# First edge stage of a graph network: row numbers straight from the payload, other release of the payload buffers, two additions set apart

## The diff under test

`take` and the copy into it go: GpSimd waits for the payload itself and reads the row numbers in it. The six columns for `meta_rows` are copied by VectorE into a small buffer (`lean`) and stored from there, three steps after the load. A payload buffer is loaded anew when its copy, ScalarE's products and VectorE's products of the old step are done, where it waited for TensorE and the store. Two 256-wide products of VectorE become one of 512. In VectorE's body both block numbers are read first; the first addition of step s-4 comes ahead of the copy and the scalar products of step s-3, the second one behind these and ahead of the other products.

```diff
--- before.py
+++ after.py
@@ -502,13 +502,13 @@
 def edge_layer0(nc, g, table, pay_rows, meta_rows, acc):
 
     STEPS = NTS // QUAD
-    RING = 4
+    RING, LAG = 4, 3
     EXT = D + 2 * CV
     with Phase(nc, "e0") as ph:
         two = range(2)
         iota_i, iota = ph.sb("iota_i", [P, P], I32), ph.sb("iota", [P, P])
         pay = [ph.sb(f"pay{k}", [P, QUAD, PAY]) for k in range(RING)]
-        take = [ph.sb(f"take{k}", [P, QUAD], I32) for k in range(RING)]
+        lean = [ph.sb(f"lean{k}", [P, QUAD, META]) for k in range(RING)]
         rows = [ph.sb(f"rows{k}", [P, QUAD, EXT]) for k in range(RING)]
         feat = [ph.sb(f"feat{k}", [P, QUAD, AGG0 + CS]) for k in two]
         same = [ph.sb(f"same{k}", [P, QUAD, P]) for k in two]
@@ -517,9 +517,9 @@
         sums = [[ph.ps(f"sums{k}{q}") for q in range(PER)] for k in two]
         row_in, = g.pool_dmas["e0"]
         pay_in, meta_out = ph.sems_of("pay_in", RING), ph.sems_of("meta_out", RING)
-        (consts, cleared, take_set, ext_set, same_set, scalars_set, along_set, sides_set, dots_set, cross_set, feats, sv_set, sums_ps,
+        (consts, cleared, lean_set, ext_set, same_set, scalars_set, along_set, sides_set, dots_set, cross_set, feats, sv_set, sums_ps,
          added) = (ph.sem(n) for n in (
-             "consts", "cleared", "take_set", "ext_set", "same_set", "scalars_set", "along_set", "sides_set", "dots_set", "cross_set",
+             "consts", "cleared", "lean_set", "ext_set", "same_set", "scalars_set", "along_set", "sides_set", "dots_set", "cross_set",
              "feats", "sv_set", "sums_ps", "added"))
         SV, CR, DOT, S0, V2, T1 = 0, 192, 288, 320, 384, AGG0
         LO, TO, SH = WNUM, WNUM + 1, WNUM + META
@@ -538,14 +538,16 @@
                 def step(s):
                     if s.exists():
                         if s.reuses(RING):
-                            sp.wait_ge(meta_out[s.j], s.dma(1))
-                            sp.wait_ge(sums_ps, s.count(PER * (1 - RING), PER))
+                            sp.wait_ge(lean_set, s.count(1 - RING))
+                            sp.wait_ge(sv_set, s.count(1 - RING))
+                            sp.wait_ge(feats, s.count(1 - RING))
                         sp.dma_start(pay[s.j][:, :, :], rows_of[:, bass.ds(s.t() * QUAD, QUAD), :]).then_inc(pay_in[s.j], 16)
-                    t = s.back(1)
+                    t = s.back(LAG)
                     if t.exists():
-                        sp.wait_ge(pay_in[t.j], t.dma())
-                        sp.dma_start(meta_of[:, bass.ds(t.t() * QUAD, QUAD), :], pay[t.j][:, :, LO:LO + META]).then_inc(meta_out[t.j], 16)
-                run_steps(sp, step, 1, RING, STEPS, [(PER * RING, PER * (j + 1 - RING)) for j in range(RING)] + [(16, 16 * c) for c in (-1, 0, 1)])
+                        sp.wait_ge(lean_set, t.count(1))
+                        sp.dma_start(meta_of[:, bass.ds(t.t() * QUAD, QUAD), :].rearrange("p t w -> p (t w)"),
+                                     lean[t.j][:, :, :].rearrange("p t w -> p (t w)")).then_inc(meta_out[t.j], 16)
+                run_steps(sp, step, LAG, RING, STEPS, [(RING, c) for c in range(-RING, RING + 1)])
                 for k in range(RING):
                     sp.wait_ge(meta_out[k], 16 * (STEPS // RING))
 
@@ -557,14 +559,14 @@
                     if not t.exists():
                         return
                     pool.wait_ge(consts, 1)
-                    pool.wait_ge(take_set, t.count(1))
+                    pool.wait_ge(pay_in[t.j], t.dma())
                     if t.reuses(RING):
                         pool.wait_ge(feats, t.count(1 - RING))
                         pool.wait_ge(ext_set, t.count(1 - RING))
                     for q in range(QUAD):
                         pool.indirect_dma_start(out=rows[t.j][:, q, 0:D], out_offset=None, in_=table,
-                                                in_offset=bass.IndirectOffsetOnAxis(ap=take[t.j][:, q:q + 1], axis=0)).then_inc(row_in[t.j], 16)
-                run_steps(pool, step, 0, RING, STEPS, [(RING, c) for c in range(1 - RING, RING + 1)])
+                                                in_offset=bass.IndirectOffsetOnAxis(ap=pay[t.j][:, q, TO:TO + 1].bitcast(I32), axis=0)).then_inc(row_in[t.j], 16)
+                run_steps(pool, step, 0, RING, STEPS, [(RING, c) for c in range(1 - RING, RING + 1)] + [(16, 16)])
 
             @block.tensor
             def _(pe):
@@ -609,20 +611,35 @@
                 dve.tensor_copy(iota[:, :], iota_i[:, :]).then_inc(cleared, 1)
                 dve.wait_ge(cleared, 2)
 
-                def indices(t):
+                def pack(t):
+                    dve.wait_ge(pay_in[t.j], t.dma())
                     if t.reuses(RING):
-                        dve.wait_ge(row_in[t.j], t.value(16 * QUAD, 16 * QUAD * t.off))
-                    dve.wait_ge(pay_in[t.j], t.dma())
-                    dve.tensor_copy(take[t.j][:, :].unsqueeze(2), pay[t.j][:, :, TO:TO + 1].bitcast(I32)).then_inc(take_set, 1)
-
-                def products(t):
+                        dve.wait_ge(meta_out[t.j], t.dma(1))
+                    dve.tensor_copy(lean[t.j][:, :, :], pay[t.j][:, :, LO:LO + META]).then_inc(lean_set, 1)
+
+                def place(t, k):
+                    number = dve.value_load(g.blk[0:1, bass.ds(t.t() * PER + k, 1)], min_val=0, max_val=BLOCKS - 1)
+                    return acc[:, bass.ds(number * AGG0, AGG0)]
+
+                def add(t, k, at):
+                    dve.wait_ge(sums_ps, t.count(k + 1, PER))
+                    if k or t.reuses(1):
+                        dve.wait_ge(added, t.count(k, PER))
+                    dve.tensor_tensor(at, at, sums[t.j % 2][k][:, 0:AGG0], ALU.add).then_inc(added, 1)
+
+                def scalars(t):
                     b, r, f, w = t.j % 2, rows[t.j], feat[t.j % 2], pay[t.j]
                     dve.wait_ge(row_in[t.j], landed(t))
                     if t.reuses(2):
                         dve.wait_ge(sums_ps, t.count(-PER, PER))
                         dve.wait_ge(sv_set, t.count(-1))
-                    dve.tensor_tensor(f[:, :, T1:T1 + CS], w[:, :, CS:2 * CS], r[:, :, 0:CS], ALU.mult).then_inc(scalars_set, 1)
-                    dve.tensor_tensor(f[:, :, S0:S0 + CS], w[:, :, 0:CS], r[:, :, 0:CS], ALU.mult)
+                    first = f[:, :, S0:S0 + CS]
+                    dve.tensor_tensor(bass.AP(first.tensor, first.offset, [first.ap[0], first.ap[1], [T1 - S0, 2], [1, CS]]),
+                                      w[:, :, 0:2 * CS].rearrange("p q (k m) -> p q k m", k=2),
+                                      bcast(r[:, :, 0:CS].unsqueeze(2), (P, QUAD, 2, CS)), ALU.mult).then_inc(scalars_set, 1)
+
+                def products(t):
+                    b, r, f, w = t.j % 2, rows[t.j], feat[t.j % 2], pay[t.j]
                     dve.tensor_tensor(same[b][:, :, :], bcast(iota[:, :].unsqueeze(1), (P, QUAD, P)),
                                       bcast(w[:, :, LO:LO + 1], (P, QUAD, P)), ALU.is_equal).then_inc(same_set, 1)
                     if t.reuses(1):
@@ -650,21 +667,17 @@
                                       bcast(w[:, :, 2 * CS + 2 * CV:WNUM].unsqueeze(2), (P, QUAD, 3, CV)), ALU.mult).then_inc(feats, 1)
 
                 def step(s):
-                    t = s.back(1)
+                    t, old = s.back(3), s.back(4)
+                    at = [place(old, k) for k in range(PER)] if old.exists() else ()
+                    if old.exists():
+                        add(old, 0, at[0])
                     if t.exists():
-                        indices(t)
-                    t = s.back(3)
+                        pack(t)
+                        scalars(t)
+                    if old.exists():
+                        add(old, 1, at[1])
                     if t.exists():
                         products(t)
-                    t = s.back(4)
-                    if t.exists():
-                        for k in range(PER):
-                            number = dve.value_load(g.blk[0:1, bass.ds(t.t() * PER + k, 1)], min_val=0, max_val=BLOCKS - 1)
-                            at = acc[:, bass.ds(number * AGG0, AGG0)]
-                            dve.wait_ge(sums_ps, t.count(k + 1, PER))
-                            if k or t.reuses(1):
-                                dve.wait_ge(added, t.count(k, PER))
-                            dve.tensor_tensor(at, at, sums[t.j % 2][k][:, 0:AGG0], ALU.add).then_inc(added, 1)
                 run_steps(dve, step, 4, RING, STEPS, peel=2)
```

## What the kernel has to compute

```python
w0, w1, w2, w3, w4 = jnp.split(w, [64, 128, 160, 192], axis=-1)
xs = s[dst]
xv = v[dst]
out0a = w0 * xs
out0b = w3 * (jnp.einsum('emi,ei->em', xv, sh1) * INV_SQRT3)
out1a = (w1 * xs)[:, :, None] * sh1[:, None, :]
out1b = w2[:, :, None] * xv
out1c = w4[:, :, None] * (jnp.cross(xv, sh1[:, None, :]) * INV_SQRT2)
tp = jnp.concatenate([out0a, out0b, out1a.reshape(E, -1), out1b.reshape(E, -1), out1c.reshape(E, -1)], axis=-1)
agg = jax.ops.segment_sum(tp, src, num_segments=N) / DENOM
```

## Baseline

| what | before |
|---|---|
| time, median of 3 (lowest to highest) | 22161.85 us (22158.01 to 22174.27) |
| profiled execution, its own time | 22145.37 us |
| span in the profile | 22143.8 us |
| first edge stage (2940 to 6220 us), 432 steps | 3280 us, 7.59 us for a step |
| busy in it: VectorE, GpSimd, TensorE, ScalarE | 2705.24, 1933.84, 1963.60, 1420.04 us |
| granted TensorE clock in its slices | 0.79 to 0.82 of full speed |
| DMA share in its slices | 0.55 to 0.61 |
| VectorE, one each: addition L667, one-hot L626, 384-wide product, 256-wide product, copy L616 | 654, 684, 549, 422, 166 ns |
| payload load, issue to landing, median | 4.0 us |

### Profiler output for the unedited kernel

One profiled execution on the slowest core, in us unless ns is written; L12 is line 12 of the kernel. 1 busy time (PEld: TensorE's weight loads), 2 busy tenths in 40 slices (PEclk: granted clock), 3 DMA queues, 4 the chain that ended last, 5 costly groups with the idle time before them and its releaser, 6 DMA issues. The chain is left out here.

```text
span 22143.8 us, 398365 instructions
## 1 busy us (share of the span) xinstructions
PE 16949.7 (77%) x95690; PEld 12712.1 (57%) x95690; DVE 17159.7 (77%) x40394; ACT 10311.8 (47%) x31430; POOL 12822.7 (58%) x13097
## 2 busy tenths in 40 slices
PE   1366656656569999999999999457777996777899
PEld 1122222222247888888888888345556885555688
DVE  8433378888858888888889998877777887777788
ACT  0133334444427777777777777223333223333322
POOL 2677765566636767666667777257773006777300
PEclk7677778888889999999999999689999999999999
DMA  1366655555574444444444444432222002222200
GB/s 39 108 172 172 172 119 110 109 109 109 108 223 121 122 122 122 122 120 123 123 122 124 123 123 123 119 78 61 61 61 36 6 6 61 61 61 61 31 6 6
DMA packets 1798610, 2131.88 MB, mean 96 GB/s; under 512 B 621200, under 2 KB 1473328, under 8 KB 1797904
## 3 DMA queue, kind: packets, MB, share of 16 engines
q0 software_dynamic: 567456, 1314.26, 22.7%
q1 hardware_dynamic: 1231088, 816.86, 14.9%
HBM read 1518.49 MB, written 611.44 MB: 96 GB/s over the span
## 5 line engine op out<-in xcount | busy, mean ns | idle before, releaser
L1576 PE MATMUL e_sums<-e_feat,e_same 128*128 128x272 f32 x13824 | 3449.0, 404 | 1351.0 <-ACT e_feat L1597 1231.8
L1558 POOL DMA_INDIRECT e_rows<-x,e_take x3456 | 3613.8, 1046 | 1121.7 <-issue 1048.3
L1576 PEld LDWEIGHTS e_sums<-e_feat,e_same 128*128 128x128 f32 x13824 | 2597.1, 193 | 2202.6 <-issue 1590.2
L581 PE MATMUL e_sums<-e_feat,e_same 128*128 128x480 f32 x3456 | 1963.6, 724 | 1366.8 <-DVE e_feat L649 1366.8
L565 POOL DMA_INDIRECT e_rows<-table,e_take x1728 | 1933.8, 1119 | 1353.2 <-issue 1307.7
L1152 ACT ACTIVATE e_m<-e_th,e_yt 128x64 f32<-128x64 f32 x6480 | 2301.0, 426 | 0.0
L581 PEld LDWEIGHTS e_sums<-e_feat,e_same 128*128 128x128 f32 x3456 | 802.6, 244 | 2527.4 <-issue 2424.5
L1014 POOL DMA_INDIRECT e_srow<-src_table,e_at x1620 | 1612.8, 996 | 926.4 <-issue 918.2
L1025 POOL DMA_INDIRECT comb<-e_crow,e_at x1620 | 1670.2, 1031 | 803.1 <-issue 529.3
L600 ACT ACTIVATE e_feat<-e_feat,e_pay 128x64 f32<-128x64 f32 x5184 | 1284.7, 334 | 1816.6 <-DVE e_feat L624 1755.0
L709 POOL TENSOR_TENSOR n_stats<-n_stats,n_power 128x1 f32<-128x1 f32 x250 | 145.4, 581 | 3416.4 <-DVE n_stats L694 3329.3
(11 more groups left out here) (311 smaller groups left out, 44471.0 us busy)
## 6 DMA issues: line engine op xcount, KB each, us to landing
e_pay<-pay_rows SPq DMA_DIRECT2D x432, 470.0 KB, 4.0
order_keys<-key_row SPq DMA_DIRECT2D x810, 128.0 KB
e_keys<-key_row SPq DMA_DIRECT2D x810, 128.0 KB, 3.3
comb<-n_comb SPq DMA_DIRECT2D x600, 164.0 KB, 2.0
e_rows<-x,e_take POOLq DMA_INDIRECT x3456, 2.6
order_feat<-in_attr_T SPq DMA_DIRECT2D x810, 64.0 KB, 3.8
e_basis<-in_attr_T SPq DMA_DIRECT2D x1620, 32.0 KB
e_comps<-in_attr_T SPq DMA_DIRECT2D x1620, 32.0 KB
```

Of the source, the lines that this page charges most:

```text
L581: ins = pe.matmul(sums[b][q // G][:, 0:AGG0], same[b][:, q, :], feat[b][:, q, 0:AGG0], start=q % G == 0, stop=q % G == G - 1)
L1558: pool.indirect_dma_start(out=rows[t.j][:, q, :], out_offset=None, in_=x, in_offset=bass.IndirectOffsetOnAxis(ap=take[t.j][:, q:q + 1], ax ...
L1576: ins = pe.matmul(sums[b][q // G][:, 512 * h:512 * h + HALF], same[b][:, q, :], feat[b][:, q, h * HALF:(h + 1) * HALF], start=q % G == 0, ...
```

## On the chip

Run time went up by 5.2%.

The changed kernel takes 23307.18 us (median of 8, 23292.76 to 23318.74) against 22159.93 us (median of 8) for the kernel before on the same chip: ratio 1.0517, 95% interval 1.0506 to 1.0529. It is 1147 us slower. All of that is in the stage that was changed. From the start of its first addition to that of its last the stage took 2957.5 to 6219.7 us before, 3262 us, and now takes 2954.6 to 7369.2 us, 4415 us. That is 1152 us more.

A forecast was written before the change was run, and what follows sets the result against it. VectorE and TensorE taking turns were to bound the stage: 5.5 + 0.65 + 4.2 + 0.2, given as 10.5 us a step, times 432 about 4540 us against 3280, 1250 us more. Forecast 23400 us, range 22700 to 23850 us.

The forecast's parts named there:

- What sets the pace: Changed stage: VectorE and TensorE take turns, the first addition asking for sums TensorE has only just begun; 1250 us more.
- The way out that the prediction named: Head of VectorE's body: reading two block numbers lasts until sums are ready; about 21800 us; chance of faster 0.04.
- The sum: One step of the changed stage: four terms in turn, given as 10.5 us, times 432 about 4540 us against 3280.
- passes: TensorE's eight matmul passes of a step, counted from VectorE's last product: some 5.5 us.
- one-hot to last product: VectorE's stretch of work in a step while TensorE has no passes to do: 4.2 us.
- handovers: Gaps in a step where VectorE and TensorE pass work to each other: about 0.2 us.
- the payload waits: VectorE waiting for the payload in the kernel before: 255.5 us in all, said to go with the change.
- the gap between the additions: VectorE's wait between a step's two additions in the kernel before: 138.9 us, said to go with the change.
- The clock's share: TensorE's eight passes: the slow length, some 5.5 us, holds; with 3.48 us throughout, 8.5 us a step and 22570 us.
- The rule used for it: TensorE's passes: 3.48 us after 1.85 us idle, 5.32 and 6.40 us after 5.47 and 4.19 us idle.
- What the rest of the change gains: The stage without the additions' move: earlier payload, additions apart and merged scalar product save some 350 to 400 us.
- GpSimd has slack: GpSimd, payload and gathers in the changed stage: they have slack in a step of 10 us.

## Afterwards

### Why the prediction was right

**What sets the pace: right.** The prediction said that the additions, put at the head of VectorE's body, would ask for sums that TensorE has only just begun, so that the two engines take turns. This is the main cause of the measured outcome, 1147 us more. VectorE's waits for the sums went from 4.6 us to 1775.8 us, at 863 of 864 additions. On a second chip, where the kernel before took 22052.53 us, it took 23268.67 us with the additions alone moved and all else as it was, and the changed kernel with its additions alone put back behind the products took 21808.49 us. The way out that the prediction named, that the two reads of block numbers at the head would last until the sums are ready, failed by size: where the sums are ready VectorE idles 1.17 us there, and in a step of the changed kernel it waits 3.57 us for them.

**The sum: right, with two small terms off.** Forecast were 5.5 us of passes, 0.65 us for the second addition, 4.2 us from one-hot to last product and 0.2 us of handovers, 10.5 us. Measured were 5.18, 0.57, 4.24 and 0.27 us, 10.26 us. The passes were sized too high by 0.3 us: 5.5 us is what the slow groups of the kernel before lasted on average (4.99 to 6.40 us, mean 5.47 us, for the eight between 5300 and 5420 us), and there the clock fell and came back at a different point of each. In the changed kernel nearly every group is alike (5.18 us), with four to five passes at the lower level and the rest at the full one. Over 432 steps 0.24 us is 104 us, and the forecast of 23400 us was 93 us over the 23307.18 us measured. Two slips stand in the working. The four terms add up to 10.55 us, not 10.5, which would have made the forecast about 23440 us. And VectorE was said to work 6.9 us of each step of the kernel before: its own rows leave 7.0 us without the payload waits and 6.7 us without the gap between the additions as well, and the instructions are busy for 6.26 us. No term rests on that figure.

**The clock's share: right, and now shown.** The prediction took the passes at the length they have after TensorE has idled about 5 us, not at 3.48 us, and gave 22570 us for a kernel where they stay at 3.48 us. With ten passes on constants a step, which keep TensorE at work in its idle time, the eight passes took 3.48 us and the kernel 22554.67 us (on the second chip, where the kernel before was 107 us faster). The clock over the stage was no lower in the changed kernel than before, 0.83 against 0.81: what is new is that VectorE waits for the slow passes. Of the stage's extra time against the changed kernel with its additions put back, 4415 - 2952 = 1463 us, the clock is 732 us and the turn-taking at full clock the other 731 us (stages taken from profiles of the two chips).

**The rule used for it was too simple.** The prediction read "short idle time, 3.48 us; long idle time, over 5 us" from three rows of the kernel before. Over that kernel's whole stage it fits: 214 of 215 groups after less than 2.5 us of idle time took 3.48 us, and none of 212 after more than 3 us did. It doesn't carry over. With the additions left at the head of the body but made those of one step earlier, whose sums were ready, groups took 5.18 us after only 1.90 us of idle time:

```profile
4300.27 3.48 PE L583 MATMUL e_sums<-e_feat,e_same 128*128 128x480 f32 x8 [3.60 <-DVE e_feat L666]
4307.79 5.18 PE L583 MATMUL e_sums<-e_feat,e_same 128*128 128x480 f32 x8 [4.04 <-DVE e_feat L666]
4314.88 5.18 PE L583 MATMUL e_sums<-e_feat,e_same 128*128 128x480 f32 x8 [1.90 <-DVE e_feat L666]
4321.96 5.18 PE L583 MATMUL e_sums<-e_feat,e_same 128*128 128x480 f32 x8 [1.90 <-DVE e_feat L666]
```

and one took 3.48 us after 3.60 us. Neither is an exception in that kernel: of 125 groups after 1.8 to 2.0 us of idle time 95 took longer than 3.48 us, and of 116 after 3.5 to 4.0 us 23 took 3.48 us. So the idle time just before a group doesn't by itself fix its length. The picture of a clock that is low when the group begins is too simple as well: in the changed kernel the granted clock was 1.00 over 5 us of idle time and 0.50 only from some 0.3 us after the group's start. For the 5 us of this change the reading gave nearly the right length all the same.

**What the rest of the change gains: right in kind, somewhat too high.** The prediction gave 350 to 400 us for the payload waits, the gap between the additions and the merged product. With the additions put back, all the rest of the change gains 244 us (21808.49 against 22052.53 us), although it keeps the gap, which was 138.9 us of the forecast. The payload waits were 255.5 us in the kernel before and are gone, so that part is near its forecast: 211 to 261 us without the gap. The gap was taken to be removed by setting the additions apart. It was, but more idle time came at the head of the body: with the additions there and their sums ready, VectorE idled 504.8 us ahead of them against 293.5 us with each read of a block number beside its addition, and the kernel was 150 us slower. The reads are the likely cause; no run changed them alone. The prediction gave them no price. In the changed kernel they have none, behind the wait for TensorE.

**GpSimd has slack: right.** GpSimd's row with the largest total in the changed kernel, 1939.3 us of waiting for the payload, looks like a new limit. With the additions alone moved in the kernel before that row is absent and a step takes the same 10.24 us. With the additions put back it is absent too. GpSimd waits for a payload that is asked for only when VectorE ends its products four steps earlier, and VectorE is the one that is late.

### What to carry to other kernels

Before an instruction moves within a loop body, write down for each operand how long ago its producer was started, not only that the order stays legal: here the sums went from a whole body old to just begun, and the same instructions cost 5% of the kernel. Where two engines start to take turns, add the clock to the sum, since each turn of the other engine is idle time for TensorE; in this stage the clock was half of the loss. The largest wait in a profile need not be the limit: move the suspected cause alone and see whether the row and the pace go together.

### What the runs showed of the hardware that was not expected

**Useless work made the kernel faster.** Ten passes a step on constants raised the granted clock from 0.83 to 1.00 and took 732 us off the stage of the changed kernel.

**The clock was at its full level while TensorE idled.** In the changed kernel the granted clock stayed at 1.00 over the 5 us of idle time ahead of each of 53 groups spread over the stage. It fell to 0.50 some 0.3 us after the passes had begun, and was back at 1.00 before they ended.

**With a store of 12 KB a step in fewer, longer pieces the DMA engines were less busy.** In the kernel before, `meta_rows` was stored from the six columns in the payload; the change stores it from a small buffer in one run for each partition. At the same pace of 10.24 us a step, this is the DMA traffic from 3500 to 4700 us with the additions alone moved (strided store), and then with the whole change:

```profile
DMA packets 101143, 96.34 MB, mean 80 GB/s; under 512 B 71136, under 2 KB 78624, under 8 KB 101143
...
q0 software_dynamic: 22464, 38.37, 20.6%
q1 hardware_dynamic: 78679, 57.97, 18.5%
...
meta_rows<-e_pay SPq DMA_DIRECT2D x118, 12.0 KB, 5.0
```

```profile
DMA packets 56229, 96.27 MB, mean 80 GB/s; under 512 B 26230, under 2 KB 33736, under 8 KB 56229
...
q1 hardware_dynamic: 33696, 57.76, 17.2%
q0 software_dynamic: 22533, 38.51, 13.4%
...
meta_rows<-e_lean SPq DMA_DIRECT2D x117, 12.0 KB, 1.4
```

The bytes are the same. The store has 384 packets a step less, lands in 1.4 us where it took 5.0 us, and the gathers' own packets, unchanged in number and size, take 13.4% of the engines' time in place of 20.6%; their median from issue to landing is 2.8 us in place of 4.1 us. The Trainium skill, in "DMA: Bandwidth & Descriptors", "Why small descriptors are slow (HBM only)", puts a fixed cost on each packet and on each descriptor. The trace agrees as far as it goes: the same bytes in fewer pieces took less of the engines' time. Neither the store's own landing nor the shorter packets of the gathers was taken apart: the moment at which the store is issued and the release of the payload buffers differ between these two kernels too.
